# Attention matrix M without folded per-head weights: G times Wv, per-head 64x64 products, a block-diagonal product with Wo, and a sum with Wq

### What does this kernel compute?

```python
# x: (32, 256, 128); Wq, Wk, Wv: (128, 1024); Wo: (1024, 128)
def _L0_attn_ref(x, Wq, bq, Wk, bk, Wv, bv, Wo, bo):
    q = (x @ Wq + bq).reshape(b, l, N_HEAD, HEAD_DIM)
    k = (x @ Wk + bk).reshape(b, l, N_HEAD, HEAD_DIM)
    v = (x @ Wv + bv).reshape(b, l, N_HEAD, HEAD_DIM)
    scores = jnp.einsum('blhd,bmhd->bhlm', q, k) * scale
    attn = jnp.einsum('bhlm,bmhd->blhd', scores, v)
    out = attn.reshape(b, l, N_HEAD * HEAD_DIM) @ Wo + bo
    return out

def _L0_ffn_ref(x, w_gate, w_up, w_down):
    gate = fp4_linear(x, w_gate)          # fp4_linear quantises x and w
    y = fp4_linear(x, w_up)
    h = jax.nn.silu(gate) * y
    return fp4_linear(h, w_down)

x = x + _L0_attn_ref(_layernorm(x), ...)
x = x + _L0_ffn_ref(_layernorm(x), ...)
```

### What was edited?

A and B are no longer folded. For each sequence TensorE computes G times the centred Wv (two column blocks of 512), ScalarE copies it, TensorE forms sixteen per-head products S of 64x64 with the centred Wk (the even heads in one half of the PSUM partitions, the odd ones in the other), ScalarE copies them into the diagonal blocks of eight 128x128 matrices whose other blocks are zero, TensorE multiplies these with Wo into T, ScalarE copies T in two halves, and TensorE sums eight products with the centred and scaled Wq into M. At the start, Wk and Wv are centred by a product with a centring matrix. The per-head products of the start are gone. `gv` is the two blocks with Wv, `s_products`, `t_products` and the shorter `m_sum` follow it.

```diff
-            def gb_copy(i, c):
-                after(act, s_gbp, i, NC, c + 1)
-                nc.scalar.copy(GB[:, c, :], ps_gb[c % 2][:, :]).then_inc(s_gbs, 1)
+            def gv_copy(i, c):
+                after(act, s_gvp, i, 2, c + 1)
+                nc.scalar.copy(GV[:, 512 * c:512 * c + 512], ps_gv[c][:, :]).then_inc(s_gvs, 1)
+
+            def s_copy(i):
+                after(act, s_sp, i)
+                for r in range(2):
+                    rows = slice(r * HEAD_DIM, (r + 1) * HEAD_DIM)
+                    nc.scalar.copy(S_T[rows, :, rows], ps_s[rows, :].rearrange("p (a b) -> p a b", b=HEAD_DIM)).then_inc(
+                        s_ss, 1)
+
+            def t_copy(i, c):
+                after(act, s_tp, i, 2, c + 1)
+                nc.scalar.copy(T_sb[:, 512 * c:512 * c + 512], ps_gv[c][:, :]).then_inc(s_ts, 1)
...
             def step(i, s):
                 X, U, V = i - 1, i - 2, i - 3
                 if have(i):
-                    gb_copy(i, 0)
+                    gv_copy(i, 0)
+                    gv_copy(i, 1)
                 if have(U):
                     xz_high_part(U)
                 if have(V):
                     h_square(V)
-                if have(i):
-                    gb_copy(i, 1)
                 if isinstance(i, int) and i == 2:
                     ffn_copies()
                 if have(i):
-                    gb_copy(i, 2)
+                    s_copy(i)
+                    t_copy(i, 0)
+                    t_copy(i, 1)
                 if have(X):
 
                     after(act, s_sh2, X)
@@ -424,8 +431,6 @@
                     silu_of(U, 0)
                 if have(X):
                     ln_apply(lambda t: seq(X, t * D, D), lambda t: xn[:, t * D:(t + 1) * D], rstd2, shift2, s_xn)
-                if have(i):
-                    gb_copy(i, 3)
...
+            def wq_centred(c):
+                pairs = slice(c * HN, (c + 1) * HN)
+                bank = ps_gv[c][:, :].rearrange("p (a b) -> p a b", b=P)
+                dve.wait_ge(s_wtp, c + 1)
+                nc.vector.tensor_scalar(w_last[:, pairs], bank[:, :, P - 1], SCALE, None, ALU.mult).then_inc(s_wlast, 1)
+                dve.wait_ge(s_wlast, c + 1)
+                nc.vector.scalar_tensor_tensor(out=wq_T[:, pairs, 0:P - 1], in0=bank[:, :, 0:P - 1], scalar=SCALE,
+                                               in1=w_last[:, pairs].unsqueeze(2).to_broadcast([P, HN, P - 1]),
+                                               op0=ALU.mult, op1=ALU.subtract).then_inc(s_wtc, 1)
...
+            def centred(n, c, bank, s_done):
+
+                pe.wait_ge(s_win[n], 16)
+                pe.wait_ge(s_bv, 32)
+                cols = slice(512 * c, 512 * c + 512)
+                nc.tensor.matmul(bank[:, :], centre[:, :], wqkv_in[n][:, cols], start=True, stop=False)
+                nc.tensor.matmul(bank[:, :], last_one[:, :], b_row[n - 1][:, cols], start=False,
+                                 stop=True).then_inc(s_done, 1)
...
+            for c, bank in enumerate((ps_gate, ps_up)):
+                centred(1, c, bank, s_wkp)
             for c in range(2):
-                projection_transposes(1, c)
-            pe.wait_ge(s_qbias, 4)
-            pe.wait_ge(s_pad, 4)
-            pe.wait_ge(s_wtc, 3)
-            a_products(0)
-            a_products(1)
-            projection_transposes(2, 0)
-            pe.wait_ge(s_wtc, 4)
-            pe.wait_ge(s_wtca, 2 * HN)
-            a_products(2)
-            projection_transposes(2, 1)
-            a_products(3)
-
+                centred(2, c, ps_h[c], s_wvp)
             pe.wait_ge(s_bT, 1)
             gram(0, 0)
-
-            pe.wait_ge(s_win[3], 32)
-            pe.wait_ge(s_wtc, 6)
-            for g in range(NC):
-                head_products(g, b_banks[g], wkv_T[1], wo_in)
...
-            def gb(i, c):
+            def gv(i, c):
 
                 if c == 0:
                     after(pe, s_ghi, i)
-                if c < 2:
-                    after(pe, s_gbs, i - 1, NC, c + 3)
-                else:
-                    after(pe, s_gbs, i, NC, c - 1)
+
+                after(pe, s_ts, i - 1, 2, c + 1)
                 if isinstance(i, int) and i == 0:
 
-                    pe.wait_ge(s_blo, c + 1)
+                    pe.wait_ge(s_wtc, 2)
+                    pe.wait_ge(s_vlo, c + 1)
                 cols = slice(512 * c, 512 * c + 512)
-                nc.tensor.matmul(ps_gb[c % 2][:, :], G_hi[:, :], B_hi[:, cols], start=True, stop=False)
-                nc.tensor.matmul(ps_gb[c % 2][:, :], G_hi[:, :], B_lo[:, cols], start=False, stop=False)
+                nc.tensor.matmul(ps_gv[c][:, :], G_hi[:, :], wv_hi[:, cols], start=True, stop=False)
+                nc.tensor.matmul(ps_gv[c][:, :], G_hi[:, :], wv_lo[:, cols], start=False, stop=False)
                 if c == 0:
                     after(pe, s_glo, i)
-                nc.tensor.matmul(ps_gb[c % 2][:, :], G_lo[:, :], B_hi[:, cols], start=False,
-                                 stop=True).then_inc(s_gbp, 1)
+                nc.tensor.matmul(ps_gv[c][:, :], G_lo[:, :], wv_hi[:, cols], start=False,
+                                 stop=True).then_inc(s_gvp, 1)
+
+            def s_products(i):
+
+                after(pe, s_gvs, i, 2)
+                if isinstance(i, int) and i == 0:
+                    pe.wait_ge(s_wks, 2)
+                for j in range(NP):
+                    for r in range(2):
+                        head = slice((2 * j + r) * HEAD_DIM, (2 * j + r + 1) * HEAD_DIM)
+                        rows = slice(r * HEAD_DIM, (r + 1) * HEAD_DIM)
+                        last = nc.tensor.matmul(ps_s[rows, j * HEAD_DIM:(j + 1) * HEAD_DIM], GV[:, head], wk[:, head],
+                                                start=True, stop=True)
+                last.then_inc(s_sp, 1)
+
+            def t_products(i):
+
+                after(pe, s_ss, i, 2)
+                if isinstance(i, int) and i == 0:
+                    pe.wait_ge(s_win[3], 16)
+                    pe.wait_ge(s_off, 2)
+                for j in range(NP):
+                    last = nc.tensor.matmul(ps_gv[j // HN][:, (j % HN) * P:(j % HN + 1) * P], S_T[:, j, :],
+                                            wo_in[:, j, :], start=True, stop=True)
+                    if j % HN == HN - 1:
+                        last.then_inc(s_tp, 1)
 
             def m_sum(i, c):
 
                 if c == 0:
 
                     after(pe, s_x1, i - 1)
-                after(pe, s_gbs, i, NC, c + 1)
+                    if isinstance(i, int) and i == 0:
+                        pe.wait_ge(s_qbias, 1)
+                after(pe, s_ts, i, 2, c + 1)
                 for k in range(4):
-                    first, last = c == 0 and k == 0, c == NC - 1 and k == 3
-                    mm = nc.tensor.matmul(ps_m[:, M_], A_T[:, 4 * c + k, :], GB[:, c, k * D:(k + 1) * D], start=first,
-                                          stop=last)
-                if last:
-                    mm.then_inc(s_mp, 1)
+                    j = 4 * c + k
+                    last = nc.tensor.matmul(ps_m[:, M_], wq_T[:, j, :], T_sb[:, j * P:(j + 1) * P],
+                                            start=(j == 0), stop=(j == NP - 1))
+                if c == 1:
+                    last.then_inc(s_mp, 1)
...
-                    gb(i, 0)
+                    gv(i, 0)
+                    gv(i, 1)
                 if have(U):
                     z_transposes(U)
-                if have(i):
-                    gb(i, 1)
                 if isinstance(i, int) and i == 2:
                     ffn_transposes()
                 if have(i):
-                    m_sum(i, 0)
-                    gb(i, 2)
+                    s_products(i)
                 if have(U):
                     gate_up(U, 0)
                 if have(i):
-                    m_sum(i, 1)
-                    gb(i, 3)
+                    t_products(i)
+                    m_sum(i, 0)
                 if have(U):
                     gate_up(U, 1)
                 if have(i):
-                    m_sum(i, 2)
+                    m_sum(i, 1)
                 if have(V):
                     h_transposes(V)
-                if have(i):
-                    m_sum(i, 3)
```

More of the change, by code:

```diff
@@ L83, in preln_block @@
         wqkv_in = [sb(f"w{n}_in", [P, HD]) for n in "qkv"]
[L84 to L95, removed]
+        bias_in = sb("bias_in", [NP, P])
+        bias_T = sb("bias_T", [P, NP])
+        w_last = sb("w_last", [P, NP])
+        centre = sb("centre", [P, P])
+        last_one = sb("last_one", [1, P])
+        b_row = [sb(f"b{n}_row", [1, HD]) for n in "kv"]
+        wk = sb("wk", [P, HD])
+        wq_T = sb("wq_T", [P, NP, P])
+        wo_in = sb("wo_in", [P, NP, D])
+        wv_hi = sb("wv_hi", [P, HD], F32R)
+        wv_lo = sb("wv_lo", [P, HD], F32R)
         bo_row = sb("bo_row", [P, D])
@@ L122, in preln_block @@
         G_lo = sb("G_lo", [P, D], F32R)
-        GB = sb("GB", [P, NC, 512])
```

(114 more changed lines are left out.)

22 lines of the change are left out of this document (10 added, 12 removed).

### Where does the old version spend its time?

The page is one execution under the profiler, slowest core; times in us unless marked ns, Lnnn a source line. Parts: engine busy times, 40 slices in busy tenths (PEclk is TensorE's granted clock), DMA queues, the critical chain, the costliest instruction groups (busy, mean ns, idle before and its releaser), DMA issues.

```text
span 409.0 us, 9190 instructions
## 1 busy us (share of the span) xinstructions
PE 393.0 (96%) x2818; PEld 364.1 (89%) x2818; DVE 355.8 (87%) x969; ACT 242.2 (59%) x569; POOL 115.3 (28%) x271
## 2 busy tenths in 40 slices
PE   4999999999999999999999999999999999999856
PEld 3888899999999999999999999999999999999745
DVE  6477898989898889998988998989888999898996
ACT  4656665666556656665565566655655666556342
POOL 4034122333332223333322233333222333331100
PEclk9999999999999999999999999999999999999998
DMA  8940000000000000000000000000000000000000
GB/s 222 315 136 0 2 2 14 15 13 13 13 13 13 5 8 13 13 13 13 13 13 12 1 13 13 13 13 13 13 13 0 13 13 13 13 13 14 14 15 26
DMA packets 11358, 11.19 MB, mean 27 GB/s; under 512 B 761, under 2 KB 10962, under 8 KB 11346
## 3 DMA queue, kind: packets, MB, share of 16 engines
q1 hardware_dynamic: 11346, 11.04, 9.0%
HBM read 6.84 MB, written 4.19 MB: 27 GB/s over the span
## 4 chain that ended last, share of the span: by engine, by line
PE 89%; DVE 5%; POOL 1%; DMA 1%; ACT 1%; issue 1%; SPq 0%; POOLq 0%
PE ps_m L842 27%; PE ps_h L892 9%; PE ps_gb L828 7%; PE ps_gb L831 7%; PE ps_gb L827 7%; PE ps_h L884 5%; PE ps_x L777 3%; PE ps_m L811 3%; PE ps_up L875 2%; PE ps_up L872 2%; PE ps_gate L872 2%; PE ps_up L871 2%; PE ps_gate L875 2%; PE ps_gate L871 2%; PE ps_x L852 2%; PE ps_x L775 2%
## 5 line engine op out<-in xcount | busy, mean ns | idle before, releaser
L370 ACT COPY GB<-ps_gb 128x512 f32<-128x512 f32 x128 | 75.1, 587 | 102.1 <-PE ps_gb L831 101.7
L842 PE MATMUL ps_m<-GB,A_T 128*128 128x128 f32 x1024 | 135.3, 276 | 0.1
L842 PEld LDWEIGHTS ps_m<-GB,A_T 128*128 128x128 f32 x1024 | 127.5, 191 | 7.0 <-ACT GB L370 5.4
L295 POOL TENSOR_TENSOR var<-mv,eps 128x2 f32<-128x2 f32 x64 | 28.0, 438 | 262.5 <-DVE mv L462 262.5
L827 PE MATMUL ps_gb<-B_hi,G_hi 128*128 128x512 f32 x128 | 61.0, 477 | 0.0
L831 PE MATMUL ps_gb<-B_hi,G_lo 128*128 128x512 f32 x128 | 50.9, 398 | 0.0
L828 PE MATMUL ps_gb<-B_lo,G_hi 128*128 128x512 f32 x128 | 50.9, 397 | 0.0
L892 PE MATMUL ps_h<-wd_T,hz_T 128*128 128x128 f32 x372 | 48.1, 280 | 1.2 <-ACT hz_T L388 1.2
L892 PEld LDWEIGHTS ps_h<-wd_T,hz_T 128*128 128x128 f32 x372 | 45.2, 196 | 1.7 <-ACT hz_T L388 1.7
L298 POOL TENSOR_TENSOR rstd<-var,half 128x2 f32<-128x2 f32 x64 | 44.6, 697 | 5.0
L544 DVE TENSOR_TENSOR h<-ps_up,silu 128x352 f32<-128x352 f32 x62 | 32.5, 524 | 15.0 <-ACT silu L404 14.3
(11 more groups left out here) (149 smaller groups left out, 765.6 us busy)
## 6 DMA issues: line engine op xcount, KB each, us to landing
out_dram<-x_all SPq DMA_DIRECT2D x31, 128.0 KB, 1.7
x_all<-in_L_attn_x_dram SPq DMA_DIRECT2D x1, 3840.0 KB, 16.4
wq_in<-in_L_attn_Wq_dram SPq DMA_DIRECT2D x1, 512.0 KB, 3.7
wk_in<-in_L_attn_Wk_dram SPq DMA_DIRECT2D x1, 512.0 KB, 4.7
wv_in<-in_L_attn_Wv_dram SPq DMA_DIRECT2D x1, 512.0 KB, 6.9
wo_in<-in_L_attn_Wo_dram SPq DMA_DIRECT2D x2, 256.0 KB, 7.7
x_all<-in_L_attn_x_dram SPq DMA_DIRECT2D x2, 128.0 KB, 5.8
ffn_in<-in_L_ffn_w_down_dram SPq DMA_DIRECT2D x1, 176.0 KB, 6.8
```

The source lines that it names most:

```text
L370: nc.scalar.copy(GB[:, c, :], ps_gb[c % 2][:, :]).then_inc(s_gbs, 1)
L842: mm = nc.tensor.matmul(ps_m[:, M_], A_T[:, 4 * c + k, :], GB[:, c, k * D:(k + 1) * D], start=first, stop=last)
```

### How long did it take before?

| quantity | value |
|---|---|
| median of 3 runs | 413.1 us (411.36 to 415.68) |
| span of the profiled execution | 409.0 us |
| TensorE matmul busy | 393.0 us (96%) |
| TensorE weight load busy | 364.1 us (89%) |
| VectorE busy | 355.8 us (87%) |
| ScalarE busy | 242.2 us (59%) |
| GpSimd busy | 115.3 us (28%) |
| TensorE's share of the chain that ended last | 89% |
| L842, sums with A: 1024 records | 135.3 us, 276 ns each |
| L827, L828, L831, G times B: 384 records | 61.0 + 50.9 + 50.9 us |
| L370, ScalarE copy of a 128x512 block | 587 ns each |
| L404, ScalarE silu 128x352 | 469 ns each |
| L466, VectorE reduction to block maxima | 856 ns each |

### What was predicted before the run?

TensorE was taken to bound the kernel; new waits of 2.7 us made a sequence some 14.2 us, 2.6 more, 78 us over 30 sequences. Less 2 us of weight preparation: 413 + 78 - 2 = 489 us, range 458 to 522.

### Faster or slower?

Run time went up by 20.9%.

The kernel after the change takes 498.2 us (median of four runs, 497.51 to 500.54) against 412.2 us for the kernel before: a ratio of 1.209, with a 95% interval from 1.202 to 1.215. It is 86 us slower.

A forecast was written before the change was run, and what follows sets the result against it.

The forecast's parts named there:

- TensorE's work: Matmuls of one sequence on TensorE: from 11.65 us to 11.0 to 11.9 us, so nearly nothing is saved.
- The wait before S: TensorE before the S products: only the z transposes cover the copy of G·Wv, about 0.6 us idle.
- The wait before T: TensorE before T: the two copies of S need 1.4 us, gate_up covers 0.97 us, leaving 0.45 us.
- The wait before the second gate_up: TensorE there: the first silu, behind both copies of T, and the product hold the second gate_up about 1.1 us.
- The wait for M: Late h product, then VectorE's 0.86 us reduction and its neighbours delay M's eviction: about 0.6 us.
- The start: Preparation of the weights at the kernel's start: shorter, giving back about 2 us.
- The other side: Steady loop: 64x64 products overlap fully, copies hide behind VectorE's slack; 0.6 us less per sequence, about 394 us; faster 0.05.

### Why was the prediction right, and where its sum was off?

The forecast was 489 us, 78 us of it from waits of TensorE in the steady loop and 2 us given back at the start; 498.2 us was measured, against 412.2 us before the change.

The main cause is shown: in every step TensorE stands still for 2.5 us behind copies, a silu and VectorE's eviction of M, none of which held it before, while its own work stayed as large as it was. A step grew from 11.65 to 14.1 us, over 29 steps 70.9 us of the 86.7 us between the spans. With all the matmuls and copies of the change kept, but S, T and M computed from tiles that do not change, the first silu ahead of the copies of T, and M evicted ahead of the reduction over h, a step took 11.6 us again and the kernel 420.4 us, against 413.0 us for the kernel before measured beside it.

That the sum came within 9 us is in part luck, for two errors ran against each other: the loop cost 70.9 us instead of 78, and the two ends cost 15.9 us more instead of 2 us less.

- **TensorE's work is hardly changed.** Forecast: 11.0 to 11.9 us a step, the range being that of the 64x64 products, 0.9 to 1.8 us. Measured: 11.6 us, and 1.08 us for the 64x64 products. With the same products ordered by column half, first all even heads and then all odd ones, they took 1.83 us and the kernel 524.7 us, so the change stands near the cheap end because it alternates between the column halves. By the Trainium skill, "TensorEngine Tiling (Array Packing)", section Tiling Modes, different tiles can load weights and multiply in parallel, and its overview gives a speedup of up to 2 where a dimension is at most 64. The trace agrees: between the two orders the factor is 1.83 / 1.08 = 1.7.
- **The wait before S.** Forecast 0.6, measured 0.70 us. Before the change another block of G times B or a gate_up stood between most blocks and the sum that used them; now only two transposes cover ScalarE's 0.59 us copy.
- **The wait before T.** Forecast 0.45, measured 0.29 us. The forecast set 1.4 us for the two copies of 64 partitions, and from the last product of S to the first of T it was 1.36 us; but the gate_up between them covers 1.07 us of it and not 0.97. With the copies before S, T and M no longer waited for, the kernel took 467.3 us, 31 us less: a step fell by 0.90 us, 26 us over 29 steps, and the first two steps by 4.1 us.
- **The wait before the second gate_up.** Forecast 1.1, measured 1.02 us. It is no part of the data path from G to M: the first silu merely stands behind both copies of T in ScalarE's queue. With the silu put ahead of them alone, the kernel took 469.2 us, 29 us less, with nothing left out.
- **The wait for M.** Forecast 0.6, measured 0.47 us. In the next step it was 0.56 us. It grew by 0.1 us with the silu moved and to 0.62 and 0.71 us in turn with the other waits gone as well, and went when M was evicted ahead of the 0.88 us reduction. So a small part of it was hidden behind the others.
- **The start was wrong, sign and size.** Forecast: 2 us less. Measured: 12.3 us more up to the third sequence. Two steps failed. The forecast took the preparation of the weights to be shorter and gave no sum for it. What replaces the removed head products is eight FP32 products of 512 columns, four of them with a single row, which took 2.0 us each, 16 us in all, and the first product with G started 6.3 us later, at 25.1 instead of 18.8 us. About half of these 16 us is the slow pace of the start: in one run three of the same products, at a granted clock of 1.00 (the TensorE clock recorded as a share of 2.4 GHz), took 1.05 us each, and those at 0.50 took 2.0 us. In the kernel after itself the rows show 1.00 there, so that its products were at the lower level is read from their durations. And the forecast priced the first two steps like the others, though nothing of an older sequence covers their waits: they took 22.4 instead of 16.5 us. With the waits for the copies taken away they took 18.3 us, and some 1.1 us of the rest is the slow pace of the first six products with G. Without the one-row products the first product with G started at 14.9 us and the kernel took 488.3 us. The end, 3.6 us longer, was not in the sum at all: 2.3 us of it are in the last sequence's own step, up to its product with M, and 1.3 us behind it, where TensorE ran at a granted clock of 0.50 for longer than before the change. No run tried the end.
- **The other side did not happen.** For 394 us the forecast wanted 64x64 products that overlap fully and copies that hide behind slack. The first came nearly true, 1.08 us against the 0.9 set. The second did not: ScalarE, which copies, was busy 56% of the span and VectorE 69%, but TensorE waits for each copy at a fixed place of its queue.

The two rivals fell by measurement. Had the loss come from dearer matmuls, the kernel with all of them and S, T and M from tiles that do not change would have stayed near 498 us; it took 467.3 us. Had VectorE or ScalarE held the loop, it would not have run at 11.6 us a step once TensorE no longer waited for the copies, the silu and M.

### What carries over to other kernels?

When a fold of weights is undone, count the links of the new chain before the saved products: on an engine that runs its queue in order and was busy all the time, as TensorE here, each link costs the copy and its latency less what stands between the two in the queue. Look at what else stands behind the new copies in the copying engine's queue; here the largest single wait, 29 us of the run, was a silu with its operands long ready. Where small products use the two column halves of the array, alternate between them: grouping them by half cost 0.73 us a step here.

### What did the runs show of the hardware?

In these runs FP32 products on the two column halves overlapped far more when they alternated than when they were grouped by half: 0.034 us a record against 0.057 us.

```profile
25.00:30.00 5.00, 4.08 (x38) 2.83 (x38) 4.25 (x9) 1.59 (x5) 1.25 (x4) 1.00 0.00 0
```

The kernel with S, T and M from tiles that do not change, the silu moved and M evicted earlier prepares its weights with the same products, and in its profiled execution the rows do show it. First two centring products, then the rows of the stretches in which they lie:

```profile
9.79 1.13 PE L735 MATMUL ps_up<-wk_in,centre 128*128 128x512 f32 x2
...
15.80 2.08 PE L735 MATMUL ps_h<-wv_in,centre 128*128 128x512 f32 x2
```

```profile
8.74:11.90 3.16, 3.16 (x8) 0.89 (x7) 0.00 (x0) 0.59 (x1) 0.00 (x0) 1.00 1.16 305
13.80:19.81 6.01, 6.01 (x7) 1.50 (x7) 0.69 (x1) 0.59 (x1) 0.00 (x0) 0.50 1.09 348
```

In the first stretch, at 1.00, a centring or a one-row product took 1.05 us, in the second, at 0.50, the 1.2 GHz level, 2.0 us; the products with G still at 0.50 came every 0.43 us. The clock fell at about 12 us, while TensorE was busy with these very products. The durations of the kernel after are those of the lower level throughout this stretch, whatever its rows say. By the Trainium skill, "TensorE: Matmul & The Clock Gate", Part 1, the array starts at the lower of two clocks and activity releases it. The two levels agree with the trace; a fall while the engine is busy is more than that rule says, and no run here shows what brought it on. The centring products were slow with the one-row products and without them.

In the kernel after the slow pace was gone by the 64x64 products of the first sequence, which took 1.15 us from 28.73 us on, as later ones do. Without the one-row products it came back for a while after TensorE had waited 0.8 us before S and 1.4 us before T: the sixteen records of T took 3.4 us instead of 1.9, at a granted clock of 0.54 (19.8 to 23.2 us).

A ScalarE copy out of PSUM of 64 partitions by 512 took 0.583 us, one of 128 partitions by 512 took 0.587 us.
